# Two middle convolutions in one pipeline, their statistics in two halves of the samples, and a filter stage that skips table blocks of zeros

**Trace summary.** How to read it: one execution, slowest core, us unless ns; L and a number is a source line. 1 busy time by engine, 2 the same in 40 slices (tenths; PEclk the granted TensorE clock), 3 DMA queues, 4 the chain that set the end, 5 groups by cost and what they waited for, 6 DMA issues and landing times.

```text
span 1293.9 us, 37563 instructions
## 1 busy us (share of the span) xinstructions
PE 1114.1 (86%) x16374; PEld 805.3 (62%) x16374; DVE 857.3 (66%) x1028; ACT 509.2 (39%) x634; POOL 451.9 (35%) x392
## 2 busy tenths in 40 slices
PE   2889999999999999999226448877889999999997
PEld 1879999999999999998112134332334444444443
DVE  6354485775757485663869969989979545455453
ACT  3234635555464635453222147637761212112100
POOL 1443646546464556554238735412210000000000
PEclk9989999999999999999666759889999999999999
DMA  5011020202002010100002123322354455555451
GB/s 186 15 32 42 3 71 3 71 3 62 12 3 71 3 38 4 39 3 4 1 16 67 59 57 97 94 57 70 77 135 134 119 157 151 152 162 151 119 163 68
DMA packets 52613, 89.55 MB, mean 69 GB/s; under 512 B 9307, under 2 KB 37211, under 8 KB 51452
## 3 DMA queue, kind: packets, MB, share of 16 engines
q1 hardware_dynamic: 52476, 87.45, 23.8%
HBM read 36.89 MB, written 11.99 MB: 38 GB/s over the span
## 4 chain that ended last, share of the span: by engine, by line
PE 68%; DVE 22%; issue 4%; SPq 3%; DMA 2%; ACT 1%; POOL 1%; DVEq 0%; ACTq 0%; POOLq 0%
PE psum L1431 36%; PE psum L1645 14%; PE psum L1656 10%; DVE small L861 2%; PE psum L1466 2%; PE psum L1576 2%; DVE small L690 2%; DVE arena L912 1%; DVE small L575 1%; DVE arena L867 1%; SPq L510 1%; DVE arena L947 1%; DMA arena<-arena 1%; PE psum L1479 1%; DVE arena L954 1%
## 5 line engine op out<-in xcount | busy, mean ns | idle before, releaser
L1431 PE MATMUL psum<-arena 128*128 128x64 f16 (+2 forms) x11904 | 513.4, 207 | 19.4 <-DMA arena<-arena 16.0
L1431 PEld LDWEIGHTS psum<-arena 128*128 128x128 f16 x11904 | 496.4, 98 | 35.1 <-issue 16.2
L614 DVE TENSOR_TENSOR arena<-psum,arena 128x512 f32<-128x512 f32 x128 | 87.5, 689 | 196.7 <-PE psum L1431 169.6
L1645 PE MATMUL psum<-arena 128*128 128x480 f16 (+2 forms) x960 | 196.2, 365 | 0.0
L1645 PEld LDWEIGHTS psum<-arena 128*128 128x128 f16 x960 | 94.3, 98 | 100.1 <-issue 2.2
L1324 POOL TENSOR_TENSOR arena<-arena 128x256 f16<-128x256 f32 x63 | 50.6, 804 | 297.4 <-ACT arena L1116 297.4
L1328 POOL TENSOR_SCALAR arena<-arena,constants_f 128x256 f16<-128x256 f16 x126 | 136.4, 1111 | 0.0
L1656 PE MATMUL psum<-arena 120*128 120x512 f16 (+1 forms) x576 | 127.1, 379 | 0.8 <-DMA arena<-edge_columns 0.8
L1112 ACT ACTIVATE arena<-arena 128x256 f16<-128x256 f32 x63 | 26.5, 420 | 226.4 <-issue 122.2
L1656 PEld LDWEIGHTS psum<-arena 120*128 120x128 f16 (+1 forms) x576 | 56.0, 97 | 68.6 <-issue 1.2
L1576 PE MATMUL psum<-arena 128*64 128x512 f16 x576 | 70.1, 404 | 22.6 <-DMA arena<-arena 22.4
(11 more groups left out here) (188 smaller groups left out, 1573.6 us busy)
## 6 DMA issues: line engine op xcount, KB each, us to landing
arena<-edge_columns SPq DMA_DIRECT2D x160, 80.0 KB
arena<-in_filter_tables SPq DMA_DIRECT2D x8, 1280.0 KB, 6.7
X<-in_x SPq DMA_DIRECT2D x16, 512.0 KB, 4.7
arena<-arena SPq DMA_DIRECT2D x32, 256.0 KB, 4.0
out<-X SPq DMA_DIRECT2D x16, 512.0 KB, 2.9
arena<-arena SPq DMA_DIRECT2D x48, 132.0 KB, 2.4
arena<-arena SPq DMA_DIRECT2D x32, 140.0 KB, 2.5
arena<-arena SPq DMA_DIRECT2D x16, 264.0 KB, 2.5
```

Source lines behind the costliest of these rows:

```text
L614: v.tensor_tensor(out_, bank_rows(k), biasrow, ALU.add).then_inc([g.staged0, g.staged1][k], 1)
L1431: last = mm(conv[k][:, c0:c1], win[:, kk, lx, y + e, dx:dx + W, :].rearrange("p w s -> p (w s)"), wt[:, lw, d, w0:w1], start=(n == 0), sto ...
L1645: mm(bank[4 * s + 2 * f + hf][:, C * lo:C * hi], tb[:, f, d + 2, lt], xt[s][:, hf, lx, YP + d + lo:YP + d + hi].rearrange("p y c -> p (y c)"),
```

**Timings so far.**

| what | us |
|---|---|
| time, median of 3 runs | 1291.17 (1289.93 to 1292.34) |
| the profiled execution: its time / its span | 1295.7 / 1293.9 |
| PE busy over the span | 1114.1 (86%) |
| DVE / ACT / POOL busy | 857.3 (66%) / 509.2 (39%) / 451.9 (35%) |
| L0's last softmax: first reduction begins | 627.08 |
| L1: first normalisation begins | 667.68 |
| L1: last addition begins | 745.29 |
| L2: first matmul of the convolution begins | 768.44 |
| L2: last statistics of a sample end | 854.35 |
| mean granted TensorE clock of the profiled execution | 0.937 |

**Reference program.**

```
x = x + L0(gn(x))    # q, k, v 3x3 and bias 7x7 convolutions, softmax attention over rows
x = x + L1(gn(x))    # 3x3 convolution of round(127 * t / max|t|): one maximum for the whole tensor
x = x + L2(gn(x))    # per sample: pooled mean -> 32 hidden -> 3x3 depthwise kernels, applied to that sample
x = x + L3(gn(x))    # relu(center - lstd * surround); 21x21 Gaussian kernels at angle t*pi/8, t = sample % 8,
                     # sigmas (3.65, 3.65/8) for the centre and three times that for the surround
```

**Patch.**

- L1 and L2 are one sequence of 36 turns on DVE, with L2 17 turns behind L1; PSUM is used in 3 slots of two banks in place of 4. The statistics of L1's output, the hidden layer and the kernels are worked out for samples 0 to 7 and 8 to 15 apart, in five steps each, between the turns.
- L1's clamp below is done by ACT's Relu (127 is added to the shift), DVE clamps above and rounds, and ACT writes the windows. POOL has no part in L1.
- POOL zeroes only the borders of the windows. The extremes of pair 6 are taken later. At the start, the weights of the side taps are split after the first low window, and the first copies of the high and the low part are issued apart.
- Half of the edge loads of L3 are issued by ACT from t = 1 on. Windows of the filter tables that are zero for an angle are skipped, by (angle, centre or surround, window). Most loops over samples are written out.

```diff
--- before.py
+++ after.py
...
+LAG1 = 4
+LEAD = 17
+NPS = 3
...
-    return f, half, tab.reshape(NT, P, 2 * NWIN * 2 * P)
+    filled = tab.any(axis=(1, 4, 5))
+    return f, half, tab.reshape(NT, P, 2 * NWIN * 2 * P), filled
...
+        def slot_psum(q):
+            return psum[:, 1024 * (q % NPS):1024 * (q % NPS) + 1024]
+
+        def slot_banks(q):
+            return [bank[2 * (q % NPS) + hf] for hf in range(2)]
...
+            copy_rows(0, 0, NY // 2, g.first_b, (0,))
             sp.wait_ge(g.first_lo, 2)
-            copy_rows(0, 0, NY // 2, g.first_b)
+            copy_rows(0, 0, NY // 2, g.first_b, (1,))
...
+            def windows1(n):
+                k = n % NS
+                sp.wait_ge(g.q1_ready, 2 * (n + 1))
+                wait_reuse(sp, g.c1_done, n - NS + 1)
                 shift(k, 1)
...
-            each_sample(sp, 0, B // NS, windows1)
-            each_sample(sp, 0, B // NS, windows2)
+            for n in range(B):
+                windows1(n)
+            sp.wait_ge(g.c1_done, B)
+            for n in range(B):
+                windows2(n)
...
-            def load_edges(t, s):
+            def load_edges(t, s, halves=(0,)):
                 sp.wait_ge(edge_out[s], 128 * (t + 1))
-                for h in range(2):
+                for h in halves:
                     for part, at_, r0, n, a in ((0, 0, 0, 4, 1), (0, 4, 0, 4, 2), (0, 8, 0, 4, 3),
                                                 (1, 0, 0, 4, 4), (1, 4, 0, 4, 5), (1, 8, 0, 2, 6), (1, 10, 2, 2, 0)):
                         sp.dma_start(edges[s][NBW * at_:NBW * (at_ + n), part, h],
                                      edge_dram[s, h, NBW * r0:NBW * (r0 + n), :, C * a:C * (a + NY)]
-                                     ).then_inc(edge_in[s], 16)
-
-            def prefetch(t, s):
+                                     ).then_inc((edge_in if h == 0 else right_in)[s], 16)
...
-                extremes1(j, ALU.max, xmax)
-                extremes1(j, ALU.min, xmin)
+                if not (isinstance(j, int) and j == NPAIR - 2):
+                    extremes1(j, ALU.max, xmax)
+                    extremes1(j, ALU.min, xmin)
...
+            split_weights(w_cent, 4 * NSIDE, NRAW)
...
             first_low(g.first_hi, 1, 0, NY // 2, g.first_lo)
+            split_weights(w_side, 0, 4 * NSIDE)
...
             softmax_halves(NPAIR - 1)
+            extremes1(NPAIR - 2, ALU.max, xmax)
+            extremes1(NPAIR - 2, ALU.min, xmin)
             add_attention(NPAIR - 1, range(4))
...
-                v.tensor_scalar(y12[:, n % NS], y12[:, n % NS], QMAX, MAGIC, ALU.min, ALU.add).then_inc(g.rounded, 1)
-
-            def clamp1(n):
-                v.wait_ge(g.rounded, n + 1)
-                v.wait_ge(g.c1_done, n - NS + 1 + free12["c1_done"])
-                v.tensor_scalar(a12[0:96, n % NS, 0, 0:NY, PAD1:PAD1 + W], y12[0:96, n % NS], MAGIC - QMAX, MAGIC,
-                                ALU.max, ALU.subtract).then_inc(g.q1_ready, 1)
...
+            def kernels_of(h, step):
+
+                of, half = slice(NT * h, NT * h + NT), slice(2 * NT * h, 2 * NT * h + 2 * NT)
+                mean_, e_ = mvall[:, half][:, 0:2 * NT:2], mvall[:, half][:, 1:2 * NT:2]
+                if step == 0:
+                    v.wait_ge(g.x2_ready, NT * (h + 1))
+                    v.tensor_copy(mvx[:, half][:, 0:2 * NT:2], mean_)
+                    link(v.tensor_tensor(s16[0][:, of], mean_, mean_, ALU.mult))
+                    v.tensor_tensor(mvx[:, half][:, 1:2 * NT:2], e_, s16[0][:, of], ALU.add).then_inc(g.gst_mv, 1)
+                elif step == 1:
+                    v.wait_ge(g.gst_done, h + 2)
+                    v.wait_ge(g.pool_mean, h + 1)
+                    link(v.tensor_copy(gall[:, half], tp[1][:, 0:2 * NT]))
+                    rstd_a(link, gall[:, half][:, 0:2 * NT:2], gall[:, half][:, 1:2 * NT:2], s16[0][:, of],
+                           s16[1][:, of], g.gst_var)
+                elif step == 2:
+                    rstd_b(link, s16[1][:, of], rs[:, of], s16[3][:, of], s16[4][:, of], g.gst_sd, h + 2)
+                    link(v.tensor_scalar(scale12[:, of], rs[:, of], XS, None, ALU.mult))
+                    link(v.tensor_tensor(s16[3][:, of], gmean[:, of], scale12[:, of], ALU.mult))
+                    v.tensor_scalar(shift12[:, of], s16[3][:, of], -1.0, None, ALU.mult).then_inc(g.l2_scale, 1)
+                    v.wait_ge(g.l2_scale, h + 1)
+                    link(v.tensor_tensor(s16[3][:, of], tp[1][:, 2 * NT:3 * NT], gmean[:, of], ALU.subtract))
+                    v.tensor_tensor(s16[5][:, of], s16[3][:, of], rs[:, of], ALU.mult).then_inc(g.hid_ready, 1)
+                elif step == 3:
+                    v.wait_ge(g.hid_mm, h + 1)
+                    v.wait_ge(g.m1_in, 48)
+                    v.tensor_scalar(hid[0:C, of], tp[1][0:C, 3 * NT:4 * NT], one[7][0:C, :], 0.0, ALU.add, ALU.max
+                                    ).then_inc(g.hid_ready, 1)
+                else:
+                    v.wait_ge(g.kv_mm, h + 1)
+                    ks = kv[:, :, of]
+                    link(v.tensor_scalar(ks, tp[0][:, 0:12 * NT].rearrange("p (v b) -> p v b", v=12), KS, None, ALU.mult))
+                    kb = ks.rearrange("p v b -> p b v")
+                    link(v.tensor_copy(kv16[:, of, 0, :], kb))
+                    link(v.tensor_tensor(kv16[:, of, 1, :], kb, kv16[:, of, 0, :], ALU.subtract))
...
+            for turn in range(LEAD + B + LAG):
+                n1, n2 = turn - LAG1, turn - LEAD
+                if turn < B:
+                    round1(turn)
+                if 0 <= n1 < B:
+                    add1(n1)
+                if 0 <= n2 < B:
+                    spread_kernels(n2)
+                    low2(n2)
+                if 0 <= n1 < B:
+                    sample_stats(n1, g.x2_sum, g.x2_ready, bn)
+                if n2 >= LAG:
+                    add2(n2 - LAG)
+                    sample_stats(n2 - LAG, g.x3_sum, g.x3_ready, bn0)
+                for h in range(2):
+                    if 0 <= n1 - NT * (h + 1) < 5:
+                        kernels_of(h, n1 - NT * (h + 1))
+                if n2 - LAG == NT:
                     v.wait_ge(g.x3_ready, NT + 1)
-                    all_stats(2, bank[0])
+                    all_stats(3, tp[0])
...
+            def normalise1(n):
+                a.activation(y12[:, n % NS], X[:, n], ACT.Relu, **scaled(n)).then_inc(g.y1_ready, 1)
+
+            def quantised(n):
+                a.wait_ge(g.rounded, n + 1)
+                wait_reuse(a, g.c1_done, n - NS + 1)
+                for p0, p1, e in ((0, 96, 0), (96, P, 1)):
+                    a.activation(a12[p0:p1, n % NS, 0, e:e + NY, PAD1:PAD1 + W], y12[p0:p1, n % NS], ACT.Identity,
+                                 bias=unround[p0:p1]).then_inc(g.q1_ready, 1)
...
+            for turn in range(LEAD + B - 1):
+                n2 = turn - LEAD + 1
+                if turn < B:
+                    normalise1(turn)
+                if 1 <= turn <= B:
+                    quantised(turn - 1)
+                for h in range(2):
+                    if turn - LAG1 - NT * (h + 1) == 1:
+                        all_stats(h + 1)
+                if n2 == NT + 5:
+                    all_stats(3)
+                if n2 >= 0:
+                    high2(n2)
...
+            def load_right(t, s):
+                a.wait_ge([g.edge_out0, g.edge_out1][s], 128 * (t + 1))
+                for part, at_, r0, n, y in ((0, 0, 0, 4, 1), (0, 4, 0, 4, 2), (0, 8, 0, 4, 3),
+                                            (1, 0, 0, 4, 4), (1, 4, 0, 4, 5), (1, 8, 0, 2, 6), (1, 10, 2, 2, 0)):
+                    a.dma_start(edges[s][NBW * at_:NBW * (at_ + n), part, 1],
+                                edge_dram[s, 1, NBW * r0:NBW * (r0 + n), :, C * y:C * (y + NY)]
+                                ).then_inc([g.right_in0, g.right_in1][s], 16)
...
-            gp.memset(arena[:, 0:windows12_end], 0.0).then_inc(g.zero12, 1)
+            for win in (a12, b12):
+                gp.memset(win.rearrange("p k l e w -> p (k l e) w")[:, :, 0:W1:W1 - 1], 0.0)
+                last = gp.memset(win.rearrange("p k l e w -> p (k l) e w")[:, :, 0:E:E - 1, 1:W1 - 1], 0.0)
+            last.then_inc(g.zero12, 1)
...
-            def clamp1(i, k):
-                n = NS * i + k
-                gp.wait_ge(g.rounded, n + 1)
-                wait_alone(gp, g.c1_done, n - NS + 1 + free12["c1_done"])
-                gp.tensor_scalar(a12[96:P, k, 0, 1:1 + NY, PAD1:PAD1 + W], y12[96:P, k], MAGIC - QMAX, MAGIC,
-                                 ALU.max, ALU.subtract).then_inc(g.q1_pool, 1)
...
+                if q == B + NT + 2:
+                    all_stats(3)
...
                         for d in (0, -1, 1, -2, 2):
+                            if not filled[t, f, d + 2]:
+                                continue
...
                         for window, src in ((5, outer[s][:, hf]), (6 + 2 * hf, edges[s][0:NREAL, 0, hf]),
```

(145 more changed lines are left out.)

111 lines of the change are left out of this document (41 added, 70 removed).

**After the run.** The edit saved 2.9% of the run time.

The change makes the kernel faster: 1254.44 us (1253.46 to 1255.68, 4 runs) against 1291.76 us (1289.93 to 1292.53), ratio 0.971, 95% interval 0.970 to 0.973, 37 us less. The profiled execution took 1254.0 us, with a span of 1252.2. Matmuls of the filters are counted from the start of the first to the start of the last.

The account below looks back on a forecast made before the run. It took DVE to bound the chain before L1, POOL's clamp and slowed DVE work L1, DVE L2, and PE the filters. 1291 - 2 - 7 - 23 - 12 = 1247 us, range 1235 to 1263.

Parts of the forecast that it names:

- largest term: Middle convolutions L1 and L2: 23 us off, from 186.7, with L2 keeping its 5.4 us for each sample.
- The start: Start of the kernel: earlier copies let PE begin about 2 us sooner, estimated from their order.
- Ahead of the last softmax: Before L1's first normalisation: smaller zeroing and later extremes let the softmax start near 620.3, not 627.08; 7 us off.
- The first middle convolution: L1: without POOL's clamp, ACT and DVE need about 3.5 us per sample, not 4.4; 16 samples save some 13 us.
- The gap between the two convolutions: L1's last addition to L2's first matmul: 23 us, mostly waiting; split statistics hide it, cost about 10, leave 10 us.
- The filters: Filters, PE busy without a break at 0.205 us per matmul: skipping zero windows drops 60 matmuls, 12 us off.
- the edge loads as a risk: Filters at t = 4: with less PE work the edge loads may come last; no size given.
- The way to slower: Filters: ACT, held up by seven loads per sample, delivers late; PE idles 56 us in all, giving 1314; slower 0.03.

**Why the prediction was right in its result and wrong in its largest term.**

The forecast was 1247 us from four savings: 2 us at the start, 7 ahead of the last softmax, 23 in the middle convolutions, 12 in the filters. Measured was 1254.44 us against 1291.76, within the stated range of 1235 to 1263 and 7 us above the likeliest value. The largest term was nearly twice too large: the middle gave 12.4 us in the traces. Smaller ones came out larger (the start 3.5 for 2, the filters 15.2 for 12, and 1.8 on the way to the filters that no term had) and made up for part of it. That the sum lies 7 us off and not 11 is luck.

**The cause of the gain.** Three things that were shown by putting each back: 72 matmuls on zero blocks left out (14.9 us by that run), the clamp of the first middle convolution moved from DVE and POOL to ACT (8.7 us), and the zeroing and the extremes out of the way of the last softmax (7.0 us). They add up to 30.6 of the 37.3 us; of the rest, 3.5 us are the earlier start, read from the traces alone, and what is left was not taken apart. The first of the three pays in full only because ACT issues half of the edge loads: with all of them on SP and the zero blocks still left out, the kernel took 1264.63 us, 10.2 more (8.6 by the kernel before that ran beside it).

**The start, forecast 2 us.** PE begins 3.5 us earlier in the traces. High and low parts are copied apart, and the low part does not wait for the side weights. The forecast came from the order alone; this part was not run by itself.

**Ahead of the last softmax, forecast 7 us.** Right in mechanism and size: a copy of four columns on DVE took 5.61 us, until POOL's zeroing of 7.58 us was over, and the extremes took 4.61; now the reduction follows PE's last score at once, 6.8 us earlier in relation to it. Putting zeroing and extremes back cost 7.0 us. What each of the two is worth alone was not run. The Trainium skill, "SBUF — State Buffer", section "Who interferes with whom", says that VectorE and GpSimd share a pair of ports as an exclusive lock: when a VectorE instruction such as a copy runs in a mode that takes this pair, whoever issues second is blocked for the whole instruction of the other. No trace shows the copy's mode, but its times agree: copy and zeroing end within 0.03 us of one another before the change, after it, and with zeroing and extremes put back.

**The first middle convolution, forecast 13 us.** The step was that without POOL's clamp DVE and ACT each need 3.5 us for a sample in place of 4.4. The trace after has 3.48, set by ACT, and DVE's rounding takes 0.69 us where it took 1.16. With the clamp back on DVE and POOL and the rest kept, the middle is 9.7 us longer; where the statistics are one chain for all samples in both kernels, it is 12.2 us longer. So 13 was about right for a kernel without overlap. With the clamp back, POOL's passes follow one another without a pause, one in 4.03 us, and set the pace; DVE has 14.0 us of clamping and 3.3 us of slower rounding on top. No run took away the one and kept the other.

**The gap between the two convolutions, forecast 20 us hidden for 10 of extra work, 10 gained. This is the step that failed.** The prediction called the 23 us "mostly waiting and filling". DVE was busy for 15.65 of these 23.15 us, with the last addition, the small operations of the chain and the first kernels and low parts of L2. Overlap can only hide the other 7.5, and it did not do that either: DVE was idle for 22.3 us of the middle before and for 23.2 after, of which 11.1 are the rounding's waits for ACT (1.6 before). With one chain for all 16 samples and the second convolution behind the first, the kernel took 1252.12 us against 1254.44, and the middle 172.1 us against 174.2. With the clamp on DVE and POOL in both, the overlap gains 0.3 us (183.9 for 184.3). So it is worth nothing here, at best: it takes 0.6 to 3.4 us off DVE's idle time, and its second chain adds 2.8 to 3.0 us of DVE work. That "cost about 10 us" was too much, and the 20 us it was set against did not exist. The whole middle gave 12.4 us for the 23 forecast: 2.4 from smaller changes that were not tried one by one, then 0.3 from the overlap, then 9.7 from the clamp (without the overlap the clamp gives 12.2, and adding the overlap takes 2.1 back). DVE is busy for 13.3 us less.

**The filters, forecast 12 us for 60 matmuls.** 15.2 us in the traces for 72: the outer rows of the surround at t = 4 are zero in f16 too, which the forecast missed, four pairs of angle and table for three. At 0.2075 us each (318.8 us for 1536) 72 are 14.9 us. PE bound as said. The forecast named the edge loads as a risk; SP's queue was full before (about 20 us of issuing and waiting for a sample beside 19.9 of PE). With all loads on SP the filters take 314.7 us, so the skip alone would have saved 4.1 of the 15.2; with ACT's half and no window skipped they take 318.4, so the other half of the pair alone saves 0.4. Only the two together save 15.2.

**The way to slower** was ACT held up by seven loads for each sample. They take it 5.6 us, and ACT is busy for 6.5 us in 40 of the filters beside them, so nothing waits: PE is busy throughout. The forecast looked at the cost of those loads on the engine that takes them and not at what they free on SP, which was the larger effect.

**What to carry to other kernels.**

Before counting a gap between two stages as waiting, read the busy time of the binding engine in it: a pipeline hides idle time alone, and pays for a split chain twice. Less work on the engines that set the pace was worth more here (9.7 to 12.2 us) than the order of the stages (a gain of 0.3 to a loss of 2.1). When the bound engine gets less work, look at the queue that runs beside it: here 14 issues of 0.84 us each on SP would have taken back 11 of the filters' 15 us.

**What the runs showed of the hardware beyond that.**

- A load of edge columns costs its queue 0.84 us to issue on SP (14 in 11.84 us) and 0.80 on ACT (7 in 5.62), far more than a plain store of X (0.40). The Trainium skill, "DMA: Bandwidth & Descriptors", section "Issuing engines are not separate DMA queues", says that issuing from several engines only saves the sequencer's time, "which is usually small relative to the DMA itself". The trace agrees in kind: over the filters the DMA engines were busy for a share of 0.50 with all loads on SP and 0.51 with them split. In size this kernel is the exception, with 8.6 to 10.2 us at stake.
- A split chain does not get cheaper with fewer columns. The 24 f32 matmuls of the generated kernels took 5.30 us with 16 columns each (one chain) and 5.28 with 8 (the first half), both at a granted clock of 0.50 (1.2 GHz); the second half, at 1.00 (2.4 GHz), took 2.84; each small DVE operation took 0.18 us at 16 columns and 0.17 at 8.
- With all loads on SP, PE waited 2.99 us before the matmuls at 1148.6, the longest of four such waits, and the granted clock was 0.67 in the 5 us from 1150 (part of it at 1.2 GHz) and 1.00 in the next 5. The four waits add up to 7.8 us, and the filters are 11.1 longer; 1.6 of the difference is the edge matmuls' own time (118.4 us for 116.8). So such a wait can cost more than itself.
